# Low halves of the attention layers' weights: from single GpSimd passes to parts on VectorE

## The diff under test

GpSimd's passes that subtract the high half from `wqkv`, `w1` and `w2` are taken out. VectorE makes the same subtractions, `wqkv` and `w1` in four parts, `w2` in two, at steps of their own in the common list. The rounding copy of `w1` (`splitMlp`, VectorE) moves one window later, and the loads of `w1` and of the next layer's `wqkv` are started when the last part is done.

```diff
+LOW_PARTS, W2_PARTS = 4, 2
...
     steps.append(("splitQkv", 0))
+    steps.extend(("lowQkv", 0, j) for j in range(LOW_PARTS))
...
+            between = []
+            if s == 3:
+                between = [("lowW2", layer, j) for j in range(W2_PARTS)]
+            if s == 4:
+                between = [("splitMlp", layer), ("lowMlp", layer, 0), ("lowMlp", layer, 1)]
             if s:
-                attention_ends(layer, s - 1, [("wo", layer, s - 2)] if s >= 2 else [])
+                attention_ends(layer, s - 1, between + ([("wo", layer, s - 2)] if s >= 2 else []))
...
-            if s == 3:
-                steps.append(("splitMlp", layer))
...
-        attention_ends(layer, last, [("wo", layer, last - 1), ("zT", layer, FF_GROUPS[0][2])])
+        attention_ends(layer, last, [("lowMlp", layer, 2), ("lowMlp", layer, 3), ("wo", layer, last - 1), ("zT", layer, FF_GROUPS[0][2])])
...
         steps.append(("res", layer, 0))
+        if more:
+            steps.extend(("lowQkv", layer + 1, j) for j in range(2))
         steps.append(("zT", layer, last - 1))
-        steps.extend([("down", layer, 0), ("zT", layer, last), ("down", layer, 1)])
+        steps.append(("down", layer, 0))
         if more:
-            steps.append(("xT", layer + 1, 0))
+            steps.append(("lowQkv", layer + 1, 2))
+        steps.extend([("zT", layer, last), ("down", layer, 1)])
+        if more:
+            steps.extend([("lowQkv", layer + 1, 3), ("xT", layer + 1, 0)])
...  SyncE
-                    elif kind == "splitW2":
+                    elif kind == "lowW2" and w == W2_PARTS - 1:
                         sp.wait_ge(out_split, 2 * (layer + 1))
                         stage(w1[layer], 2 * HID)
-                    elif kind == "splitMlp" and layer + 1 < DEPTH:
+                    elif kind == "lowMlp" and w == LOW_PARTS - 1 and layer + 1 < DEPTH:
                         sp.wait_ge(split, 2 * layer + 2)
                         stage(wqkv[layer + 1], 3 * INNER)
...  GpSimd
-                    elif kind == "splitW2":
-                        pool.wait_ge(out_high, 2 * layer + 2)
-                        nc.gpsimd.tensor_tensor(W2[1][:, 0:NM - 1, :], OutStage[...], W2[0][:, 0:NM - 1, :], ALU.subtract)
...
-                    elif kind in ("splitMlp", "splitQkv"):
-                        pool.wait_ge(split_hi, 2 * layer + (2 if kind == "splitMlp" else 1))
-                        nc.gpsimd.tensor_tensor(low, Stage[:, 0:high.shape[1]], high, ALU.subtract).then_inc(split, 1)
...  VectorE
+                    elif kind == "lowW2":
+                        dve.wait_ge(out_high, 2 * layer + 2)
+                        last = nc.vector.tensor_tensor(W2[1][:, m, :], OutStage[...], W2[0][:, m, :], ALU.subtract)
...
+                    elif kind in ("lowMlp", "lowQkv"):
+                        dve.wait_ge(split_hi, 2 * layer + (2 if kind == "lowMlp" else 1))
+                        n = high.shape[1] // LOW_PARTS
+                        part = slice(w * n, (w + 1) * n)
+                        last = nc.vector.tensor_tensor(low[:, part], Stage[:, part], high[:, part], ALU.subtract)
+                        if w == LOW_PARTS - 1:
+                            last.then_inc(split, 1)
```

More of the change, by code:

```diff
@@ L910 @@
 FF1 = NC * 2 * HID
+LOW_PARTS, W2_PARTS = 4, 2
+assert FF1 % LOW_PARTS == 0 and QKV % LOW_PARTS == 0
 HIGH_LOW = [(0, 0), (0, 1), (1, 0)]
@@ L1504, in _ @@
                         nc.gpsimd.tensor_tensor(q, q, bcast(Rn[:, heads(w)], 1, DH), ALU.mult).then_inc(qk_rot, 1)
-                    elif kind == "splitW2":
-                        pool.wait_ge(out_high, 2 * layer + 2)
[L1508 to L1511, removed]
-                    elif kind in ("splitMlp", "splitQkv"):
-                        high, low = [x[:].rearrange("p c n -> p (c n)") for x in (W1 if kind == "splitMlp" else Wqkv)]
-                        pool.wait_ge(split_hi, 2 * layer + (2 if kind == "splitMlp" else 1))
-                        nc.gpsimd.tensor_tensor(low, Stage[:, 0:high.shape[1]], high, ALU.subtract).then_inc(split, 1)
                     elif kind == "var":
@@ L1639, in _ @@
                         nc.vector.tensor_tensor(Wo[1][:], OutStage[:, 0:NHP, :], Wo[0][:], ALU.subtract).then_inc(out_split, 1)
+                    elif kind == "lowW2":
+                        dve.wait_ge(out_high, 2 * layer + 2)
+                        m, n = slice(3 * w, min(3 * w + 3, NM - 1)), rows(NM - 1)
+                        last = nc.vector.tensor_tensor(W2[1][:, m, :], OutStage[:, NHP + m.start:NHP + m.stop, :], W2[0][:, m, :],
+                                                       ALU.subtract)
+                        if w == W2_PARTS - 1:
+                            last = nc.vector.tensor_tensor(W2[1][0:n, NM - 1, :], OutStage[0:n, NHP + NM - 1, :], W2[0][0:n, NM - 1, :],
+                                                           ALU.subtract)
+                            last.then_inc(out_split, 1)
+                    elif kind in ("lowMlp", "lowQkv"):
+                        high, low = [x[:].rearrange("p c n -> p (c n)") for x in (W1 if kind == "lowMlp" else Wqkv)]
+                        dve.wait_ge(split_hi, 2 * layer + (2 if kind == "lowMlp" else 1))
[4 more added lines that the diff above has]
+                            last.then_inc(split, 1)
                     elif kind == "splitMlp":
```

## The computation

```python
def _layer(x, wqkv, qs, ksc, wo, lg, lb, w1, b1, w2, b2):
    q, k, v = jnp.split(shift_token(x) @ wqkv, 3, axis=-1)      # 256 -> 3 x 512
    q, k = rotary_xpos(l2norm(q) * qs, l2norm(k) * ksc)
    x = x + local_attention(q, k, v) @ wo                       # windows of 128, 8 heads
    h = layernorm(shift_token(x)) * lg + lb
    a, g = jnp.split(h @ w1 + b1, 2, axis=-1)                   # 256 -> 2 x 682
    return x + (a * gelu(g)) @ w2 + b2                          # 682 -> 256
for l in range(2):
    x = _layer(x, wqkv[l], ...)
```

## Where the time went without the edit

| what | value |
|---|---|
| timed, median of 3 | 506.46 us |
| profiled execution, slowest core (its own time is the span) | 502.6 us, cores 495.8 to 502.6 |
| PE busy | 394.6 us, 79% |
| DVE (VectorE) busy | 312.0 us, 62% |
| ACT busy | 204.2 us, 41% |
| POOL (GpSimd) busy | 188.7 us, 38% |
| loads into `Stage` of w1 / wqkv, issue to landing | 7.4 us (1364 KB) / 8.5 us (1536 KB) |

### Its profile

How to read it: one execution, slowest core, us unless ns; L and a number is a source line. 1 busy time by engine, 2 the same in 40 slices (tenths; PEclk the granted TensorE clock), 3 DMA queues, 4 the chain that set the end, 5 groups by cost and what they waited for, 6 DMA issues and landing times.

```text
span 502.6 us, 6328 instructions; the slowest of 8 cores (495.8 to 502.6 us)
## 1 busy us (share of the span) xinstructions
PE 394.6 (79%) x2264; PEld 329.1 (65%) x2264; DVE 312.0 (62%) x619; ACT 204.2 (41%) x492; POOL 188.7 (38%) x124
## 2 busy tenths in 40 slices
PE   0953678786799998897895987398885988689797
PEld 0451457675556586685795986388664878679686
DVE  4999999999721256655737234934858474532634
ACT  1542310012342523572834545144447465345242
POOL 3162449530225047653725002605556092200600
PEclk9977778889589999898957779799999798698899
DMA  7700014000301003000031200300000003000000
GB/s 164 220 1 1 1 43 128 0 0 1 126 0 44 0 1 97 0 3 1 5 115 54 80 7 5 97 2 1 0 2 0 2 11 112 2 5 8 4 33 21
DMA packets 13997, 17.58 MB, mean 35 GB/s; under 512 B 1446, under 2 KB 12432, under 8 KB 13968
## 3 DMA queue, kind: packets, MB, share of 16 engines
q1 hardware_dynamic: 13968, 17.19, 11.6%
HBM read 15.88 MB, written 0.66 MB: 33 GB/s over the span
## 4 chain that ended last, share of the span: by engine, by line
PE 42%; issue 8%; DVE 8%; ACT 6%; DMA 5%; POOL 0%; DVEq 0%
PE qk_ps L1242 7%; PE o_ps L1333 6%; DMA XS<-XM 5%; PE d_ps L1379 4%; PE d_ps L1266 4%; PE d_ps L1350 4%; PE a_ps L1251 4%; PE d_ps L1309 3%; PE a_ps L1273 2%; ACT SM L1428 2%; PE a_ps L1235 2%; PE d_ps L1251 2%; DVE HT L1682 2%; PE a_ps L1242 2%; PE a_ps L1321 2%
## 5 line engine op out<-in xcount | busy, mean ns | idle before, releaser
L1497 POOL TENSOR_TENSOR Rn<-Ssum,Half 128x16 f32<-128x16 f32 (+1 forms) x11 | 30.7, 2795 | 90.9 <-DVE Ssum L1605 90.9
L1333 PE MATMUL o_ps<-V,PT 128*128 128x64 f32 x304 | 49.7, 326 | 1.0 <-ACT PT L1394 1.0
L1333 PEld LDWEIGHTS o_ps<-V,PT 128*128 128x128 f32 x304 | 48.2, 244 | 2.4 <-ACT PT L1394 1.1
L1242 PE MATMUL qk_ps<-Wqkv,XT 128*128 128x512 f32 x126 | 38.1, 459 | 12.9 <-issue 10.6
L1628 DVE CUSTOM_DVE_ANT_0 SM<-d_ps,Mk 128x256 f32<-128x256 f32 (+1 forms) x80 | 28.2, 405 | 31.7 <-PE d_ps L1309 31.5
L1428 ACT ACTIVATE SM<-SM,Nb 128x256 f32<-128x256 f32 (+1 forms) x80 | 38.8, 492 | 13.1 <-DVE Nb L1628 13.1
L1242 PEld LDWEIGHTS qk_ps<-Wqkv,XT 128*128 128x128 f32 x126 | 27.1, 221 | 20.6 <-issue 14.1
L1309 PE MATMUL d_ps<-KT,QT 64*128 64x128 f32 x304 | 24.6, 304 | 19.0 <-DVE Nb L1628 15.4
L1394 ACT ACTIVATE PT<-a_ps 128x512 f32<-128x512 f32 (+1 forms) x40 | 21.1, 584 | 41.4 <-PE a_ps L1321 41.4
L1251 PE MATMUL d_ps<-ZT,W 128*128 128x384 f32 (+3 forms) x144 | 26.1, 335 | 13.5 <-DVEq L1685 13.5
L1309 PEld LDWEIGHTS d_ps<-KT,QT 64*128 64x128 f32 x304 | 20.9, 204 | 23.4 <-DVE Nb L1628 16.2
(11 more groups left out here) (202 smaller groups left out, 959.5 us busy)
## 6 DMA issues: line engine op xcount, KB each, us to landing
Stage<-wqkv SPq DMA_DIRECT2D x2, 1536.0 KB, 8.5
Stage<-w SPq DMA_DIRECT2D x2, 1364.0 KB, 7.4
Stage<-w SPq DMA_DIRECT2D x2, 640.0 KB
m_X<-x SPq DMA_DIRECT2D x8, 128.0 KB, 4.8
MixerMlp<-state_in SPq DMA_DIRECT2D x1, 1024.0 KB, 10.1
MixerMlp<-state_out_t SPq DMA_DIRECT2D x1, 1024.0 KB, 13.0
MixerMlp<-up_wt SPq DMA_DIRECT2D x1, 1024.0 KB, 7.4
MixerMlp<-down_wt SPq DMA_DIRECT2D x1, 1024.0 KB, 9.9
```

The source lines that it names most:

```text
L1242: last = nc.tensor.matmul(bank, lhs[x][c], Wqkv[y][:, c, part * INNER:(part + 1) * INNER], start=(c == 0 and (x, y) == HIGH_LOW[0]), stop= ...
L1333: last = nc.tensor.matmul(o_ps[:, cols], PT[:, u, i, blk, :], V[:, (w - 1 + blk) % 4, cols], start=(blk == blocks(layer, w)[0]), stop=(blk ...
L1497: nc.gpsimd.tensor_tensor(Rn[:, heads(w)], Ssum[:, heads(w)], Half[:, heads(w)], ALU.pow).then_inc(rn_done, 1)
```

## Timing with the edit

Change in run time: -2.6%.

The kernel after takes 492.16 us against 507.62 us (medians of 4 runs each), a ratio of 0.974 with a 95% interval of 0.969 to 0.979. In part of the executions of every kernel here, the one before included, some cores (which ones changed from run to run, and why is open) are granted less TensorE clock from about 150 us on (a mean of mostly about 0.84 in place of 0.87 to 0.89), are some 3 to 15 us longer and set the time.

A forecast was written before the change was run, and what follows sets the result against it. TensorE is busiest, but where the change acts VectorE, standing still during GpSimd's long passes, sets the time. 506.5 - 17.3 (standstill) + 1 (parts) + 1 (bias additions) + 2 (XS transfers) = 493 us, range 487 to 501.

The forecast's parts named there:

- Main cause: Small VectorE subtractions stand still during GpSimd's long passes over w1 and the second wqkv; removing this saves about 17.3 us.
- The second wqkv: GpSimd's pass from 312.1 to 318.9 us holds a small VectorE subtraction; about 7.3 us of standstill removed.
- two standstills: VectorE subtractions held during GpSimd's w1 passes, from 265.9 and 423.7 us; about 4.5 and 5.5 us removed.
- The parts are free but for 1 us: VectorE's added subtraction parts between the last windows mostly fall where it waits for a matmul; 1 us on the path.
- XS transfers behind loads, 2 us: Later w1 and wqkv loads stand ahead of small XS transfers on the same queue, delaying VectorE; 2 us added.
- the strongest way to the other side: All three loads, 23.3 us, stand in full ahead of XS transfers the path waits for; time ends at 514 us.
- The first wqkv pass: GpSimd's pass over the first wqkv holds nothing that matters; removing it gives about 0.
- The bias additions: GpSimd's bias additions now meet VectorE's hidden tiles; 1 us added.

## Looking back

### Why the prediction was right

**Main cause: right, and shown.** The prediction said that one small VectorE subtraction between SBUF tiles stands still while GpSimd makes a long pass, and that 17.3 us of such standstill would go. It was tried by putting three such passes back on GpSimd near their old places, useless, as VectorE still made every low half after them. On cores of like clock (here and below: medians over cores whose mean granted clock is at least 0.86) the span went from 477.6 us to 494.5; before the change it was 497.0. So 16.9 of the 19.4 us come with those passes, whoever makes the low halves. The passes over w1 held VectorE for 4.0 us each there on most cores, against 5.5 before, which is about what is missing. The Trainium skill, page "SBUF — State Buffer", section "Who interferes with whom", says that a VectorE instruction with two SBUF inputs contends with a GpSimd instruction that reads SBUF, that the ports they share are an exclusive lock, and that issue order decides who blocks. The trace agrees: with the passes back, the 0.69 us subtraction, begun after the pass, took 3.92 us and ended 0.55 us after it. It shows more: on six of eight cores the subtraction of the hidden tile (`HTlow`) stayed blocked through four further GpSimd additions, 3.1 us past the pass's end; on the other two it ended 0.4 us after the pass.

**The second wqkv: right, a little large.** The pass over it was put at 7.3 us of standstill; with both wqkv passes back on GpSimd the median span was 483.9 us, against 477.6 with the first alone: 6.3 us. Nor was it all the pass's: of the 7.84 us that the blocked subtraction took before, only the first 4.7 (314.25 to 318.95) lay under the pass; the rest lay under the four bias additions behind it.

**w1: cause right, size too small.** The prediction counted two standstills, 4.5 and 5.5 us, and nothing behind them. With only w1 and w2 on VectorE the span was 13.1 us below the one before. What was left out is the clock: having stood 6.04 us, TensorE worked on at 0.50, its 1.2 GHz level, and five groups of matmuls took 8.19 us that take 4.81 at 1.00; in the second layer 8.69 against 4.81. That is 3.4 + 3.9 = 7.3 us more, on one core of each trace. With the passes put back, the clock fell to 0.50 there again on all eight cores. The first standstill, too, was 5.5 us on seven of the eight cores; the slowest one, which the prediction went by, had 4.5.

**The parts are free but for 1 us: too small.** VectorE's 4.2 us of idle time ahead of the sum of `wo`'s product into XM was there mostly because TensorE was slow. On a core after the change, at full clock, the `wo` matmuls end at 269.85 and 412.33 us, 1.3 us after VectorE is through with its older work in the first layer, and VectorE, busy with w1's copy and two parts, begins the sum at 271.61 and 413.70: 1.8 + 1.4 = 3.2 us given back. TensorE's wait ahead of the next `wo` grew by as much, from 1.69 to 3.36 us and from 1.65 to 2.98.

**XS transfers behind loads, 2 us: seen, but hardly on the path.** Transfers of 4.96 us became 10.03 and 9.16 us; with the loads moved behind them, VectorE's waits for them went and the span fell by 0.7 us, no more than two series of one kernel differ. It is the place that decides: with w1 and wqkv subtracted in single VectorE passes, the wqkv load went out one window earlier, just ahead of another transfer, VectorE waited 8.4 to 10.2 us for it in place of 4.0, and the span was 6.6 us longer (some 2.6 of that by the longer passes themselves). So the strongest way to the other side, loads standing in full ahead of the path, is real here, but the change's loads go out where there is slack.

**Smaller terms.** The first wqkv pass was put at 0, and with it alone put back the span stayed at 477.6 us. The bias additions, put at 1 us, were not tried alone; in the trace after, no hidden tile's subtraction in the first layer takes more than 1.05 us in place of 0.56, so they cost 0.5 us there at most. w2 was not tried alone.

**The sum.** 493 us was forecast and 492.16 measured, a fall of 15.5 us. That it came so near is in part luck. On cores of like clock the gain is 19.4 us, 6.1 more than the 13.3 of the forecast's terms (17.3 - 4). The terms as read above make up for that: the clock +7.3, the first standstill +1.0, transfers +1.3 and bias additions +0.5; parts -2.2 and the second wqkv -1.0; 6.9 us in all, counted in part on one pair of cores. But the time is that of the slowest core, mostly one with less clock, and the median of those cores (mean granted clock under 0.86) fell by 15.7 us only, from 503.1 to 487.4. Why they gain less is open: the trace of the kernel before has no such core.

### What to carry to other kernels

When one VectorE instruction takes ten times its usual length, look at what GpSimd does in that stretch, up to the end of its whole run of instructions, not only of the longest. Price a standstill with the clock that TensorE has afterwards, by the same group of matmuls elsewhere in the trace. Where idle time is to take new work, test it against the schedule as it will be without the standstill. When work moves, look at which queue its last semaphore releases: a large load just ahead of a small transfer can cost more than the work.

### What the runs showed of the hardware

A VectorE subtraction that GpSimd blocks mostly does not get in between GpSimd's instructions: with a pass and bias additions that followed each other without a gap, it ended 0.42 us after the last of five (321.62 against 321.20), and so on 19 of the 24 cores in the three traces with that pass; on the other five it ended 0.4 us after the pass, the first of them. What decides between the two is open. After 6.04 us without work TensorE was granted 0.50 from 272 to 276 us and a mean of 0.64 from 276 to 280; after 4.57 us, with the passes put back, it was granted 0.50 as well. A 4.96 us transfer behind a load of 1.5 MB on the same queue took 9.16 and 11.06 us in two runs; the Trainium skill, page "DMA: Bandwidth & Descriptors", section "Queues, rings and completion order", says that each DMA engine takes a ring's descriptors in order, and the trace agrees.
